# FFN rows added into DRAM by an adding delivery, and a last stage that reads one row a node

## What was changed

`y` is stored twice, once in `y_rows`, whose rows become two values longer and hold the gates, and once in `moe_rows`. The second gate is stored less the first, so that the gate of an entry is `first + difference * (0 or 1)`; `second` holds that 0 or 1. In the loop VectorE multiplies each result by its gate, and the scatter adds into the node's row of `moe_rows` instead of writing one of two rows in `chosen`. `stage7` reads `moe_rows` and normalises it with VectorE and ScalarE; the output's `beta` is added to `x_all` ahead of it, in the first seven steps of `stage6`.

```diff
 # each tile's row, as it is finished
-        sp.dma_start(self.y_rows[bass.ds(a * P, P), :], self.y[:, :]).then_inc(self.sent, 16)
+        sp.dma_start(self.y_rows[bass.ds(a * P, P), 0:D], self.y[:, :]).then_inc(self.sent, 16)
+        sp.dma_start(self.moe_rows[bass.ds(a * P, P), :], self.y[:, :]).then_inc(self.sent, 16)
+
+    def keep_gates(self, sp, a):
+        sp.dma_start(self.y_rows[bass.ds(a * P, P), D:YROW], one(self.gates[:, bass.ds(a, 1), :])).then_inc(self.gates_out, 16)
...
 # last_tiles
-            sp.wait_ge(finish.sent, 16 * TILES)
+            finish.keep_gates(sp, a - 1)
+            for n, t in enumerate((a, b)):
+                sp.wait_ge(finish.gates_ready, n + 1)
+                sp.sem_inc(sp_turn, 1)
+                finish.keep_gates(sp, t)
+            sp.wait_ge(finish.gates_out, 16 * TILES)
+            sp.wait_ge(finish.sent, 32 * TILES)
...
 # stage6
-        xt = sb("xt", [P, B, D])
+        xt = sb("xt", [P, B, YROW])
...
-                pool.indirect_dma_start(chosen, bass.IndirectOffsetOnAxis(ap=put_at[:, s:s + 1], axis=0),
-                                        o_sb[:, o, :], None).then_inc(o_out, 16)
+                pool.indirect_dma_start(moe_rows, bass.IndirectOffsetOnAxis(ap=put_at[:, s:s + 1], axis=0),
+                                        o_sb[:, o, :], None, compute_op=ALU.add).then_inc(o_out, 16)
...
                     dve.wait_ge(x_tr, i)
+                    if not (head and i < 5):
+                        dve.wait_ge(o_ready, i - 4)
+                    dve.scalar_tensor_tensor(gate[:, b:b + 1], xt[:, b, D + 1:YROW], second[:, bass.ds(i - 1, 1)], xt[:, b, D:D + 1],
+                                             ALU.mult, ALU.add).then_inc(gate_ready, 1)
...
-                    dve.tensor_tensor(o_sb[:, o, :], ps_o[o][:, 0:D], b2_t[:, (k - 3) % B, :], ALU.add).then_inc(o_ready, 1)
+                    dve.tensor_tensor(o_sb[:, o, :], ps_o[o][:, 0:D], b2_t[:, (k - 3) % B, :], ALU.add).then_inc(o_added, 1)
+                    dve.wait_ge(o_added, i - 2)
+                    dve.wait_ge(gate_ready, i - 2)
+                    dve.tensor_scalar(o_sb[:, o, :], o_sb[:, o, :], gate[:, (k - 3) % B:(k - 3) % B + 1], None,
+                                      ALU.mult).then_inc(o_ready, 1)
+                if head and i < NGRP:
+                    if i == 0:
+                        dve.wait_ge(bet_in, 16)
+                    dve.tensor_tensor(x_all[:, i * GRP:(i + 1) * GRP, :], x_all[:, i * GRP:(i + 1) * GRP, :],
+                                      spread_tiles(bet[:, :]), ALU.add)
...
 # stage7, new; its matmuls, the diagonals and the double buffers are gone
+            for g in range(NGRP):
+                sp.dma_start(rows[:, tiles(g), :],
+                             moe_rows[g * GRP * P:(g + 1) * GRP * P, :].rearrange("(t p) d -> p t d", p=P)).then_inc(came[g], 16)
...
+            def moments(g):
+                dve.wait_ge(came[g], 32 if g == 0 else 16)
+                for t in range(g * GRP, (g + 1) * GRP):
+                    last = dve.bn_stats(stats[:, t, :], rows[:, t, :])
...
+            def finish(g):
+                dve.wait_ge(norm_ready, g * GRP + GRP)
+                link(dve.tensor_tensor(rows[:, tiles(g), :], rows[:, tiles(g), :], spread_tiles(gam[:, :]), ALU.mult))
+                dve.tensor_tensor(rows[:, tiles(g), :], rows[:, tiles(g), :], x_all[:, tiles(g), :], ALU.add).then_inc(out_ready, 1)
...
+                for t in range(g * GRP, (g + 1) * GRP):
+                    act.activation(rows[:, t, :], rows[:, t, :], ACT.Identity,
+                                   bias=nmr_g[:, t:t + 1], scale=rstd_g[:, t:t + 1]).then_inc(norm_ready, 1)
```

More of the change, by code:

```diff
@@ L33 @@
 PROJ = D + 2 * HEADS
+YROW = D + 2
 GRP = 7
@@ L123, in build @@
         dst_half = nc.dram_tensor("dst_half", [EPAD], I16).ap()
-        y_rows = nc.dram_tensor("y_rows", [(TILES + 1) * P, D], F32).ap()
+        y_rows = nc.dram_tensor("y_rows", [(TILES + 1) * P, YROW], F32).ap()
         listing = nc.dram_tensor("listing", [DROWS], F32).ap()
-        chosen = nc.dram_tensor("chosen", [2 * (TILES + 1) * P, D], F32).ap()
+        moe_rows = nc.dram_tensor("moe_rows", [(TILES + 1) * P, D], F32).ap()
         x_all = sb("x_all", [P, TILES, D])
@@ L209, in build @@
         passes_i = sb("passes_i", [P, 2], I32)
-        stage5(nc, listing, taken, ident, put_all, get_all, expert_l, passes_i, tile_of, region, lane, spare_id, consts5,
+        second = sb("second", [P, FFN_LIST])
+        stage5(nc, listing, taken, ident, put_all, get_all, second, expert_l, passes_i, tile_of, region, lane, spare_id, consts5,
                w1, w2, w1_sb, w2_sb, w_in)
-        stage6(nc, b1T, b1_in, b2, w1, w2, w1_sb, w2_sb, w_in, y_rows, chosen, ident, put_all, get_all, expert_l, passes_i)
+        stage6(nc, b1T, b1_in, b2, w1, w2, w1_sb, w2_sb, w_in, y_rows, moe_rows, ident, get_all, second, expert_l, passes_i,
+               fbeta, x_all)
         weights.close()
-        stage7(nc, fgamma, fbeta, chosen, out, x_all, ident, rstd, nmr, gates)
+        stage7(nc, fgamma, moe_rows, out, x_all)
 def stage1(nc, x, src, dst, W, a_src, a_dst, table, src_pad, dst_pad, dst_half, x_all, acc, ident, node_iota, node_id,
-           neg_first, mean_var, rstd, nmr, norms, raw_sc, lo_f, lo_i, chunk_range, unsorted, y_rows,
+           neg_first, mean_var, rstd, nmr, norms, raw_sc, lo_f, lo_i, chunk_range, unsorted, y_rows, moe_rows,
            listing, zeroed, finish, step_no, ones_2, turn):
@@ L336, in _ @@
             sp.wait_ge(acc_zero, 1)
-            sp.dma_start(y_rows[TILES * P:(TILES + 1) * P, :], acc[:, 0, 0:D]).then_inc(zeroed, 16)
+            sp.dma_start(y_rows[TILES * P:(TILES + 1) * P, :], acc[:, 0, 0:YROW]).then_inc(zeroed, 16)
+            sp.dma_start(moe_rows[TILES * P:(TILES + 1) * P, :], acc[:, 0, 0:D]).then_inc(zeroed, 16)
             sp.dma_start(listing.rearrange("(p c) -> p c", p=P),
@@ L821, in _ @@
             sp.wait_ge(scores_out, 16)
-            sp.wait_ge(zeroed, 32)
+            sp.wait_ge(zeroed, 48)
 class Opening:
@@ L1199, in stage3 @@
         row_in, apart_ready, hotT_ready = opening.row_in, opening.apart_ready, opening.hotT_ready
-        pool_turn = sem("pool_turn")
-        sp_turn = sem("sp_turn")
+        pool_turn = sp_turn = finish.turn_taken
         hot_ready = sem("hot_ready")
@@ L1474, with __init__ @@
 class Finish:
-    def __init__(self, nc, ctx, x_all, ident, rstd, nmr, gates, gw, gb, y_rows, lists):
+    def __init__(self, nc, ctx, x_all, ident, rstd, nmr, gates, gw, gb, y_rows, moe_rows, lists):
         def sb(name, shape, dt=F32):
@@ L1484, in __init__ @@
         self.x_all, self.acc, self.ident, self.rstd, self.nmr = x_all, None, ident, rstd, nmr
-        self.gates, self.gw, self.gb, self.y_rows, self.lists = gates, gw, gb, y_rows, lists
+        self.gates, self.gw, self.gb, self.y_rows, self.moe_rows, self.lists = gates, gw, gb, y_rows, moe_rows, lists
         self.gam_sb, self.bet_sb = sb("gam", [P, D]), sb("bet", [P, D])
@@ L1520, in __init__ @@
         self.sent, self.listed = sem("sent"), sem("listed")
-        self.dve_turn = sem("dve_turn")
+        self.gates_ready, self.gates_out = sem("gates_ready"), sem("gates_out")
+        self.turn_taken = sem("turn_taken")
     def constants(self, pool):
@@ L1572, in average @@
         link(dve.tensor_tensor(num, num, self.xn[:, :], ALU.add))
-        dve.sem_inc(self.dve_turn, 1)
+        dve.sem_inc(self.turn_taken, 1)
         link(dve.bn_stats(self.stats1[:, :], num))
-        dve.sem_inc(self.dve_turn, 1)
+        dve.sem_inc(self.turn_taken, 1)
         link(dve.bn_aggr(self.mv1[:, :], self.stats1[:, :]))
@@ L1626, in place @@
         dve.tensor_copy(one(self.gates[:, bass.ds(a, 1), 0:1]), self.rsum[:, :])
-        dve.tensor_tensor(one(self.gates[:, bass.ds(a, 1), 1:2]), self.rsum[:, :], self.ediff[:, :], ALU.mult)
+        dve.scalar_tensor_tensor(one(self.gates[:, bass.ds(a, 1), 1:2]), self.ediff[:, :], -1.0, self.rsum[:, :],
+                                 ALU.add, ALU.mult)
         dve.wait_ge(self.ranks_done, a + 1)
@@ L1662, in settle @@
         dve.tensor_copy(one(self.gates[:, bass.ds(a, 1), 0:1]), self.rsum[:, :])
-        link(dve.tensor_tensor(one(self.gates[:, bass.ds(a, 1), 1:2]), self.rsum[:, :], self.ediff[:, :], ALU.mult))
+        dve.scalar_tensor_tensor(one(self.gates[:, bass.ds(a, 1), 1:2]), self.ediff[:, :], -1.0, self.rsum[:, :],
+                                 ALU.add, ALU.mult).then_inc(self.gates_ready, 1)
     def scatter(self, pool, a, n):
@@ L1702, in norm_outer @@
         if not (isinstance(a, int) and a == 0):
-            act.wait_ge(self.sent, a * 16)
+            act.wait_ge(self.sent, a * 32)
         act.activation(self.y[:, :], self.x(a), ACT.Identity, bias=self.nmr[:, bass.ds(a, 1)],
@@ L1750, in record @@
         sp.sem_inc(turn, 1)
+        self.keep_gates(sp, a)
         for e in range(EXPERTS):
@@ L1776, in last_tiles @@
```

(158 more changed lines are left out.)

14 lines of the change are left out of this document (4 added, 10 removed).

## The program it belongs to

```python
def ffn(x, gate_w, gate_b, w1, b1, w2, b2, gamma, beta):
    topk_vals, topk_idx = jax.lax.top_k(x @ gate_w + gate_b, 2)
    topk_w = jax.nn.softmax(topk_vals, axis=-1)
    h = jax.nn.relu(jnp.einsum('bsh,ehf->bsef', x, w1) + b1)
    expert_out = jnp.einsum('bsef,efh->bseh', h, w2) + b2
    sel = jnp.take_along_axis(expert_out, topk_idx[:, :, :, None], axis=2)
    y = x + jnp.sum(topk_w[..., None] * sel, axis=2)
    mu, var = jnp.mean(y, -1, keepdims=True), jnp.var(y, -1, keepdims=True)
    return (y - mu) / jnp.sqrt(var + EPS) * gamma + beta

x = x + gnn(layernorm(x))              # x is 6250 x 256
x = x + ffn(layernorm(x)[None])[0]
```

## The kernel as it stood

| what | value |
|---|---|
| median of 3 executions | 3275.03 us (3267.95 to 3281.59) |
| the profiled execution, its own time | 3269.82 us |
| span of the profiled execution | 3268.1 us |
| TensorE busy | 1828.7 us (56%) |
| VectorE busy | 1677.3 us (51%) |
| ScalarE busy | 1139.4 us (35%) |
| GpSimd busy | 1852.8 us (57%) |
| landing of a store of 896 KB to the output | 4.7 us |

### One profiled run, no edit

One profiled execution on the slowest core, in us unless ns is written; L12 is line 12 of the kernel. 1 busy time (PEld: TensorE's weight loads), 2 busy tenths in 40 slices (PEclk: granted clock), 3 DMA queues, 4 the chain that ended last, 5 costly groups with the idle time before them and its releaser, 6 DMA issues. The chain is left out here.

```text
span 3268.1 us, 43550 instructions
## 1 busy us (share of the span) xinstructions
PE 1828.7 (56%) x9190; PEld 1487.2 (46%) x9191; DVE 1677.3 (51%) x3940; ACT 1139.4 (35%) x2125; POOL 1852.8 (57%) x1944
## 2 busy tenths in 40 slices
PE   6244444545445455454554545545455446999975
PEld 5233333434334344343443434434344336998864
DVE  7554545546455455554545645555455543333346
ACT  4233243332432333323423233332333312443342
POOL 2456566666666666666666666666666614555520
PEclk9677777777777776777777777677776768999987
DMA  5433334344443443443434444343443436333343
GB/s 190 115 114 111 107 118 127 108 122 117 118 127 111 121 125 107 128 122 112 124 108 125 118 114 125 107 127 108 122 125 106 127 71 222 108 104 100 102 166 113
DMA packets 179756, 393.55 MB, mean 120 GB/s; under 512 B 52144, under 2 KB 100576, under 8 KB 173448
## 3 DMA queue, kind: packets, MB, share of 16 engines
q0 software_dynamic: 93984, 273.52, 29.0%
q1 hardware_dynamic: 69512, 105.33, 10.5%
q10 hardware_dynamic: 16224, 14.30, 1.8%
HBM read 356.52 MB, written 36.47 MB: 120 GB/s over the span
## 5 line engine op out<-in xcount | busy, mean ns | idle before, releaser
L1265 POOL DMA_INDIRECT gat<-table,idx x1632 | 1550.8, 950 | 910.5 <-issue 458.6
L1363 PE MATMUL ps_sum<-msg,hot 128*128 128x264 f32 x3332 | 1116.4, 507 | 714.9 <-DVE msg L1410 444.9
L1363 PEld LDWEIGHTS ps_sum<-msg,hot 128*128 128x128 f32 x3332 | 842.2, 259 | 930.4 <-issue 731.9
L1410 DVE TENSOR_TENSOR msg<-gat,ps_weight 128x2304 f32<-128x2304 f32 x196 | 473.3, 2415 | 541.6 <-ACT ps_weight L1322 419.2
L1277 ACT ACTIVATE hotT<-dst_row,neg_id 128x4352 bf16<-128x4352 int16 x48 | 188.2, 3921 | 485.5 <-DMA dst_row<-dst_half 439.9
L1349 PE MATMUL ps_look<-dst_split,hotT 128*128 (+1 forms) x1666 | 81.1, 191 | 463.0 <-ACT hotT L1279 356.6
L1349 PEld LDWEIGHTS ps_look<-dst_split,hotT 128*128 128x128 bf16 x1666 | 67.2, 101 | 482.4 <-issue 474.4
L1407 DVE TENSOR_TENSOR hot<-ps_own,rel 128x1152 f32<-128x1152 f32 x196 | 250.9, 1280 | 0.0
L1562 DVE TENSOR_TENSOR num<-acc,ps_sum 128x264 f32<-128x264 f32 x49 | 21.0, 429 | 443.1 <-remote 232.1
L1322 ACT ACTIVATE ps_weight<-score 128x72 f32<-128x72 f32 x196 | 44.1, 225 | 514.0 <-DVE score L1401 492.2
L2095 PE MATMUL ps_ht<-xT,w_t 128*128 128x128 f32 x1712 | 212.7, 278 | 3.2 <-issue 1.7
(11 more groups left out here) (398 smaller groups left out, 2155.1 us busy)
## 6 DMA issues: line engine op xcount, KB each, us to landing
dst_row<-dst_half SPq DMA_DIRECT2D x49, 1088.0 KB
gat<-table,idx POOLq DMA_INDIRECT x1666
b_t<-in_L_ffn_b_dram ACTq DMA_DIRECT2D x107, 128.0 KB
w_sb<-in_L_ffn_w_dram SPq DMA_DIRECT2D x6, 2048.0 KB, 18.4
listing<-list_f SPq DMA_DIRECT2D x736, 0.5 KB
back<-chosen SPq DMA_DIRECT2D x5, 1792.0 KB, 8.5
table<-rows SPq DMA_DIRECT2D x49, 128.0 KB, 1.7
y_rows<-y SPq DMA_DIRECT2D x49, 128.0 KB
```

Source lines behind the costliest of these rows:

```text
L1265: pool.indirect_dma_start(gat[:, GSTART[g] + k, :], None, table, bass.IndirectOffsetOnAxis(ap=idx[g][:, k:k + 1], axis=0)).then_inc(landed ...
L1363: last = pe.matmul(ps_sum[:, 0:SUM], hot[:, m, k, :], msg[:, m, k, :], start=(g == 0 and k == 0), stop=(g == NG - 1 and k == n - 1))
L1410: dve.tensor_tensor(msg[:, m, 0:n, 0:D].rearrange("p j (h d) -> p j h d", d=HD), gat[:, j:j + n, 0:D].rearrange("p j (h d) -> p j h d", d=HD),
```

## Timing with the edit

New time over old: 1.0184, so slower.

The changed kernel takes 3334.85 us (median of 8 executions, 3330.82 to 3344.95), the kernel before 3275.22 us (8 executions, 3267.95 to 3283.22). The ratio is 1.0184, with a 95% interval of 1.0169 to 1.0200: it is slower by 59.6 us.

A forecast was written before the change was run, and what follows sets the result against it. The FFN loop, paced by chained deliveries beside a full-looking TensorE, and the last stage run in sequence. Last stage 49 us less, about 8 given back, 74 added by deliveries: +33, 3308 us; predicted 3305 us, range 3225 to 3385.

The forecast's parts named there:

- the deliveries are a chain: FFN loop: each of 105 deliveries waits for the one before, cycle 4.05 us, so a longer delivery lengthens it nearly whole.
- the add costs 0.7 us a delivery: FFN loop: estimated surcharge of an adding delivery, 74 us over 105 deliveries; no row prices the add.
- a third of a second pass of 2.1 us: Delivery's landing in the FFN loop: the add costs between nothing and 2.1 us; a third, 0.7 us, was taken.
- the late gate stores and the seven additions of beta give back about 8 us: FFN's start: last tiles' gate stores before the lists are read, and seven 2 us additions, lose about 8 us.
- the last stage shrinks by 49 us: Last stage: half the bytes, no matmuls, diagonal or beta addition; some 80 us against 129 us, 49 us less.
- The estimate of 60 us for VectorE: Last stage: statistics, small operations and two passes take 8.6 us a group, or 60 us for seven groups.
- the 5 us for waits: Last stage: 5 us of waits counted within its some 80 us.
- VectorE's gate arithmetic and the added stores have slack: Extra gate arithmetic on VectorE and added stores per tile: claimed to have slack; no separate cost given.
- the sum of 3308 us: Whole kernel: net 41 us less before the deliveries and 74 us for the add give +33 us, 3308 us.
- The strongest way to the other side: Deliveries: old rows read alongside the data, add under 0.1 us each, last stage's gain stays, near 3235 us; faster had 0.37.

## Looking back

### Why the prediction had the direction and missed the size

The main cause of the slower time is the adding delivery: with the deliveries writing instead of adding, and all else as changed (so that the sum is left out), the kernel took 3243.78 us instead of 3334.85, 91.1 us less and 0.9% less than the kernel before. The second cause is the load of beta behind the waits for the weights, 17.8 us. The shorter last stage gives 56 us back. Together these make 52.5 of the 59.6 us; the rest lies in pieces of 1 to 2 us.

- That the deliveries are a chain beside which TensorE has little to spare, so that a longer delivery lengthens the loop: right. From the first of 105 deliveries to the last it took 403.7 us before and 496.9 us after, and TensorE, busy 298.3 of the 300 us from 2800 to 3100 us before, was busy 254.7 after.
- That the add costs 0.7 us a delivery, 74 us in all: too little, and looked for in the wrong place. It cost 91.1 us, 0.87 a delivery. The prediction put the cost into the landing, as a third of a second pass of 2.1 us, and left the issue on GpSimd as it was. The issue rose from a median of 0.98 us with writing to 1.73 us with adding deliveries, 106.8 to 178.2 us in sum, which is 71.4 us of the surcharge; the idle time ahead of the deliveries rose by 21.7 us. From the issue's end to the end of the wait on it an adding delivery took 2.30 us (4.03 less 1.73) at the loop's end, and a writing one in the kernel before 2.12. That 0.7 came near 0.87 is luck, as the third had no row behind it.
- That the late gate stores and the seven additions of beta give back about 8 us: the step that failed outright. The additions were priced at their 2 us each; the wait for the load they need stood in the sum at nothing. SyncE issues this load behind its waits for the weights, so VectorE's first step stood 30.66 us and the first delivery went out 28.1 us later than before. With that load alone moved to ScalarE's queue the kernel took 3317.02 us, 17.8 less: the first delivery gained 24.9 us and the loop gave 7.3 of them back, with the first deliveries now among the weights' transfers. What the prediction had priced cost little: with the load moved, the first delivery came 1.9 us later after the gather of the lists than in the kernel before, and the gather itself, behind the gate stores, came 1.4 us later in the changed kernel, less than the 13 us by which it differs between the traces whose code up to there is the same.
- That the last stage shrinks by 49 us: it shrank by 56.4, from 129.5 to 73.1 us. The estimate of 60 us for VectorE had the statistics of seven tiles at 7 times 0.42 us and the small operations at 1.6 us a group, a figure for which it showed no row. In the trace seven statistics take 2.4 us from start to end. VectorE needed 56.0 us in all, its short waits included, and 3.6 us more for the last normalising, which had been put at 5. The first load (6.5 us) and the last store (7.0 us) took longer than their 5 us each, and nothing else is left on which the 5 us for waits would have been spent.
- That VectorE's gate arithmetic and the added stores have slack: right. With writing deliveries and the gate arithmetic in, first to last delivery took 405.7 us, 2.0 more than before; the stores lie ahead of the gather of the lists, which came 1.4 us later.

So the sum of 3308 us, from which the forecast took 3 without a reason, was 27 low. In the two traces, whose spans differ by 66.2 us, it was 33 low: the loop was longer than the sum had it by 19 us, the way to the first delivery by 20 (28.1 against about 8) and the step behind the last delivery by 1, less 7 for the last stage. The range up to 3385 held the time, with a width of 160 us. The direction was right, but it hung on the add, for which the prediction had only an estimate. The strongest way to the other side, an add that costs under 0.1 us a delivery, did not come; but with deliveries that write, and the load moved, the new form of the rest took 3221.31 us, 52.7 less than the kernel before, so the gain in the last stage is there, and the add spends it.

The chain cannot simply be opened. The Trainium skill, in "DMA: Bandwidth & Descriptors", section "Rules for kernel authors", says that an accumulating transfer reads its destination and writes it later with nothing holding the bytes between, and asks to wait for the earlier one. No run here took that wait away.

### What to carry to other kernels

Before a transfer in a loop is made to do more, see whether each one waits for the one before; then its surcharge, at the issue on the engine as well as at the landing, counts once a pass unless another engine sets the pace; here it was 105 times 0.87 us against 56 us saved elsewhere. When work is moved to an earlier place, follow the load it needs to the queue it is issued on and read what that queue waits for: here VectorE stood 30.66 us for a load of 128 KB, and its copies for TensorE stood behind it. An operation that no row prices is best bounded twice, at its issue and at its landing.

### What the runs showed of the hardware

The same 128 rows of a delivery cost GpSimd a median of 0.98 us to issue when they are written and 1.73 us when they are added, and 1.73 us also when only half of each row is added; the packets of a step, one gather and one delivery, double from 96 to 191 with the add and stay at 191 with half rows. Whether the packets make the issue longer was not separated. The Trainium skill, "DMA: Bandwidth & Descriptors", section "Anatomy of one DMA — SWDGE (gpsimd) path", says of descriptor generation: "You can emit a lot of descriptors before the incremental cost shows up". Here the issue took 0.75 us longer in the kernel whose steps have twice the packets; as no run shows that the packets make it longer, the traces neither bear this out nor speak against it.

Halving the bytes of an adding delivery took 46.1 us out of the loop, 0.44 us a delivery, with the issue unchanged at a median of 1.73 us.

An adding delivery took a median of 3.9 us from its issue to its landing. The first one took 7.9 us when it was issued among the loads of the weights, with the 16 DMA engines full and 352 GB/s moved.
